# End of the state-space stage of a Mamba and mixture-of-experts layer, written out by groups of 128 tokens

### What does this kernel compute?

```python
# state-space layer
xp, res = split(x @ W_in.T); xc = silu(conv(xp) + conv_b)
B, C, dt = split(xc @ W_x.T); dt = softplus(dt @ W_dt.T + b_dt)
h = exp(A * dt_t) * h + dt_t * B_t * x_t          # a scan over 1024 tokens, for each channel and state
y_t = einsum('bed,bd->be', h, C_t) + D * x_t
y = silu(y + res) @ W_out.T
x = layernorm(x + y)
# router and experts
p = softmax(x @ router_w.T); w, idx = top_k(p, 2); w = w / (w.sum() + 1e-9)
x = layernorm(x + sum_k w_k * expert[idx_k](x))   # expert: gelu(x @ w1.T + b1) @ w2.T + b2
```

### What does the change do?

The last two iterations are replaced by one function `end()` in each engine's program. Block 7 is finished by groups of 128 tokens, each with a PSUM bank of its own: ScalarE's gating, TensorE's transposes, VectorE's copy (before: ScalarE), the output projection, VectorE's residual and statistics, GpSimd's variance and power, and the normalisation on VectorE (before: ScalarE). Block 7's rows have a buffer of their own, `x_last`. Block 6's rows are turned and its logits computed beside the last scans (iteration 7, steps 13 to 15), and its router runs right after them. Of the twelve weight splits, VectorE does two in between and ten behind the tables; ScalarE does the last four behind its stores of the tails. The expert stage waits for the splits of each expert's weights by a semaphore.

```diff
...
+LAST_BANK = {"logits": 2, "ranks": 3}
...
+        x_last = dt[:, 0].rearrange("p c n -> p (c n)")[:, 0:TT * ROW].rearrange("p (j w) -> p j w", w=ROW)
...
+            for i in range(-2, BLOCKS + 1):
...
+                def end():
+                    for g in (STEPS, STEPS + 1):
+                        piece = piece_of(*divmod(g - 1, STATE))
+                        if piece is not None:
+                            hand_on(piece)
+                    wait_filled(sp, "logits", i - 2)
+                    hold(sp, held_sp)
+                    sp.dma_start(x_tok, d.x_tok[r]).then_inc(xtok_loaded, 16)
+                    sp.wait_ge(turned_in, EC * STEPS)
+                    sp.wait_ge(scan_done, EC * STEPS)
+                    hold(sp, held_sp)
+                    for m in range(W_LOADS):
+                        load_own(m)
+                    sp.wait_ge(sum_done, STEPS)
+                    sp.wait_ge(first_stored, 16 * FIRST_PARTS)
+                    for slot in range(PARTS_RING):
+                        sp.wait_ge(parts_stored[slot], 16 * len(range(slot, PARTED, PARTS_RING)))
+                    hold(sp, held_sp)
+                    for m in range(W_LOADS, W_RING * W_LOADS):
+                        load_own(m)
...
+                def turn_group(j):
+                    pe.wait_ge(ys_done, BLOCKS + j)
+                    for c in range(EC):
+                        last = nc.tensor.transpose(y_ps[:, j, c * P:(c + 1) * P],
+                                                   y_u[:, j, c * P:(c + 1) * P], t.ident[:])
+                    last.then_inc(y_turned, 1)
+
+                def out_group(j):
+                    if j < 2:
+                        pe.wait_ge(m_freed[j], max(count[u, BLOCKS - 2] for u in ("turn0", "turn1", "logits", "ranks")
+                                                   if bank_of(u, BLOCKS - 2) == j))
+                    else:
+                        pe.wait_ge(scan_done, EC * STEPS)
+                    pe.wait_ge(yt_done, BLOCKS + j)
+                    for c in range(EC):
+                        last = nc.tensor.matmul(group_bank(j)[:, 0:DIM], tmp[:, j, c * P:(c + 1) * P], t.w_out[:, c, :],
+                                                start=(c == 0), stop=(c == EC - 1))
+                    last.then_inc(out_done, 1)
+
+                def turn_rows(j):
+                    pe.wait_ge(x1_done, TT * (BLOCKS - 1) + j + 1)
+                    for k in range(KC):
+                        last = nc.tensor.transpose(group_bank(j)[:, DIM + k * P:DIM + (k + 1) * P],
+                                                   x_last[:, j, k * P:(k + 1) * P], t.ident[:])
+                    last.then_inc(x_turned, 1)
+
+                def end():
+                    for k in range(4 * STATE):
+                        if SUM_AT[k] >= 4 * STATE:
+                            sum_states(r, k)
+                    ranks()
+                    turn_group(0)
+                    turn_group(1)
+                    out_group(0)
+                    turn_group(2)
+                    out_group(1)
+                    turn_group(3)
+                    out_group(2)
+                    turn_rows(0)
+                    out_group(3)
+                    turn_rows(1)
+                    logits(0, r)
+                    turn_rows(2)
+                    logits(1, r)
+                    turn_rows(3)
+                    logits(2, r)
+                    logits(3, r)
+                    ranks(r)
+                if i == BLOCKS:
...
+                    if i == BLOCKS - 1:
+                        if at in ((13, 2), (13, 3)):
+                            turn(q - 2, r)
+                        if n == 15:
+                            logits(q, r)
...
+                def y_silu_group(j):
+                    act.wait_ge(sum_done, STEPS)
+                    nc.scalar.activation(y_u[:, j, :], y_ps[:, j, :], ACT.Silu).then_inc(ys_done, 1)
+
+                def copy_rows(j):
+                    act.wait_ge(x_turned, j + 1)
+                    nc.scalar.copy(x1_t[:, j].rearrange("p k q -> p (k q)"), group_bank(j)[:, DIM:2 * DIM])\
+                        .then_inc(x_copied, 1)
+
+                def end():
+                    router_exp()
+                    for j in range(TT):
+                        y_silu_group(j)
+                    nc.scalar.activation(var[:, TT:TT + 1], t.ones[:, 0:1], ACT.Exp)
+                    own_high(0)
+                    own_high(1)
+                    copy_rows(0)
+                    copy_rows(1)
+                    own_high(2)
+                    copy_rows(2)
+                    copy_rows(3)
+                    router_exp(r)
+                    for m in range(3, 2 * W_LOADS):
+                        own_high(m)
+                if i == BLOCKS:
...
+                    if i == BLOCKS - 1 and n >= 14:
+                        turned_out(n - 14, r)
...
-                    if i == BLOCKS and n == 0:
-                        for m in range(W_LOADS):
-                            own_high(m)
-                    if i == BLOCKS and OWN_AT <= n < OWN_AT + 8:
-                        own_high(n - OWN_AT + W_LOADS)
...
             store_tails(act, range(EXPERTS // 2, EXPERTS))
+            for m in range(2 * W_LOADS, W_RING * W_LOADS):
+                own_high(m)
...
+                def copy_group(j):
+                    dve.wait_ge(y_turned, BLOCKS + j)
+                    nc.vector.tensor_copy(tmp[:, j, :], y_ps[:, j, :]).then_inc(yt_done, 1)
+
+                def add_group(j):
+                    dve.wait_ge(out_done, j + 1)
+                    if j == 0:
+                        dve.wait_ge(xtok_loaded, 16 * BLOCKS)
+                    nc.vector.tensor_tensor(x_last[:, j, 0:DIM], group_bank(j)[:, 0:DIM], x_tok[:, j, :], ALU.add)\
+                        .then_inc(out_added, 1)
+                    dve.wait_ge(out_added, j + 1)
+                    nc.vector.bn_stats(stats[:, j, :], x_last[:, j, 0:DIM]).then_inc(stats_done, 1)
+                    dve.wait_ge(stats_done, TT * (BLOCKS - 1) + j + 1)
+                    if j == 0:
+                        dve.wait_ge(x1_done, TT * (BLOCKS - 1))
+                    hold(dve, held_dve)
+                    nc.vector.bn_aggr(mv[:, j, :], stats[:, j, :]).then_inc(norm_chain, 1)
+
+                def norm_group(j):
+                    dve.wait_ge(rstd_done, 4 * (BLOCKS - 1) + 2 * j + 2)
+                    nc.vector.tensor_scalar(x_last[:, j, 0:DIM], x_last[:, j, 0:DIM], mv[:, j, 0:1], rstd[:, j:j + 1],
+                                            ALU.subtract, ALU.mult).then_inc(x1_done, 1)
+
+                def end():
+                    router_pick()
+                    router_rank()
+                    router_sum()
+                    copy_group(0)
+                    router_invert()
+                    copy_group(1)
+                    router_place()
+                    copy_group(2)
+                    add_group(0)
+                    copy_group(3)
+                    add_group(1)
+                    norm_group(0)
+                    own_low(0)
+                    add_group(2)
+                    norm_group(1)
+                    add_group(3)
+                    norm_group(2)
+                    norm_group(3)
+                    own_low(1)
+                    router_pick(r)
+                    router_rank(r)
+                    router_sum(r)
+                    router_invert(r)
+                    router_place(r)
+                if i == BLOCKS:
...
-                        if i == BLOCKS and at == (0, 3):
-                            for m in range(W_LOADS):
-                                own_low(m)
-                        if i == BLOCKS and OWN_AT <= n < OWN_AT + 8 and q == 3:
-                            own_low(n - OWN_AT + W_LOADS)
...
-                dve.wait_ge(w_low, W_RING * W_LOADS)
...
             tables()
+            for m in range(2, W_RING * W_LOADS):
+                own_low(m)
...
+                def rstd_group(j):
+                    pool.wait_ge(norm_chain, BLOCKS + j)
+                    nc.gpsimd.tensor_scalar(var[:, j:j + 1], mv[:, j, 1:2], EPS, None, ALU.add).then_inc(rstd_done, 1)
+                    pool.wait_ge(rstd_done, 4 * (BLOCKS - 1) + 2 * j + 1)
+                    nc.gpsimd.tensor_tensor(rstd[:, j:j + 1], var[:, j:j + 1], t.minus_half[:, j:j + 1], ALU.pow)\
+                        .then_inc(rstd_done, 1)
+
+                def end():
+                    times_c(STEPS - 1, 1)
+                    router_member()
+                    router_shift()
+                    for m in range(1, 4):
+                        send_rows(BLOCKS - 3, m)
+                    router_den()
+                    router_spread()
+                    router_weigh()
+                    for j in range(TT):
+                        send_rows(BLOCKS - 3, 4 + j)
+                        rstd_group(j)
                     pool.wait_ge(sum_done, STEPS)
```

(89 more changed lines are left out.)

26 lines of the change are left out of this document (8 added, 18 removed).

### Where does the old version spend its time?

One profiled execution on the slowest core, in us unless ns is written; L12 is line 12 of the kernel. 1 busy time (PEld: TensorE's weight loads), 2 busy tenths in 40 slices (PEclk: granted clock), 3 DMA queues, 4 the chain that ended last, 5 costly groups with the idle time before them and its releaser, 6 DMA issues. The chain is left out here.

```text
span 1568.3 us, 29228 instructions
## 1 busy us (share of the span) xinstructions
PE 1347.3 (86%) x8828; PEld 1122.9 (72%) x8829; DVE 1149.2 (73%) x2000; ACT 1016.9 (65%) x1369; POOL 1035.3 (66%) x977
## 2 busy tenths in 40 slices
PE   5698898998998998997997995279999999999960
PEld 1377677677677777676776784269999999998860
DVE  5778888888988878888887894446666666665547
ACT  4898988979978978978987864133333333333324
POOL 3478778769877878878889994534444444444326
PEclk7699999999999999999999996589999999999985
DMA  7012222212322222222222326231442612411017
GB/s 258 26 51 88 68 85 85 85 62 76 108 78 74 93 78 78 89 84 76 88 69 87 97 81 209 82 102 37 162 164 87 217 61 65 137 40 38 28 63 276
DMA packets 85568, 150.12 MB, mean 96 GB/s; under 512 B 11042, under 2 KB 34210, under 8 KB 85476
## 3 DMA queue, kind: packets, MB, share of 16 engines
q1 hardware_dynamic: 70228, 116.39, 23.3%
q0 software_dynamic: 9888, 27.29, 5.3%
q10 hardware_dynamic: 5360, 5.26, 1.0%
HBM read 104.45 MB, written 44.45 MB: 95 GB/s over the span
## 5 line engine op out<-in xcount | busy, mean ns | idle before, releaser
L1161 POOL TENSOR_TENSOR arena<-arena 128x1024 f32<-128x1024 f32 x256 | 604.0, 2371 | 34.4 <-DVE arena L900 18.3
L435 PE MATMUL d_ps<-ident,arena 128*128 128x128 f32 x2048 | 330.9, 286 | 60.8 <-DVE arena L900 59.2
L435 PEld LDWEIGHTS d_ps<-ident,arena 128*128 128x128 f32 x2048 | 248.1, 147 | 180.4 <-issue 89.0
L900 DVE TENSOR_TENSOR_SCAN arena<-arena,carry,d_ps 128x512 f32<-128x512 f32 x256 | 316.1, 1268 | 52.4 <-PE d_ps L435 51.2
L900 DVE TENSOR_TENSOR_SCAN arena<-arena,d_ps 128x512 f32<-128x512 f32 x256 | 301.7, 1208 | 62.4 <-PE d_ps L435 59.8
L667 ACT ACTIVATE arena<-u_tok,b_tok 128x512 f32<-128x512 f32 x508 | 324.7, 714 | 4.2 <-PE d_ps L435 2.5
L448 PE MATMUL y_ps<-ident,arena 128*128 128x128 f32 x2048 | 302.2, 278 | 7.7 <-POOL arena L1161 7.7
L1463 ACT ACTIVATE h_t<-ht_ps 128x512 f32<-128x512 f32 x142 | 84.4, 595 | 296.8 <-PE ht_ps L1518 296.8
L685 ACT ACTIVATE arena<-dt,neg_a 128x2048 f32<-128x2048 f32 x128 | 255.6, 1997 | 2.3 <-DVE neg_a L1085 1.1
L448 PEld LDWEIGHTS y_ps<-ident,arena 128*128 128x128 f32 x2048 | 243.9, 144 | 9.3 <-POOL arena L1161 9.3
L1528 PEld LDWEIGHTS y_ps<-arena,h_parts 128*128 128x128 f32 x1704 | 213.6, 192 | 10.0 <-issue 5.1
(11 more groups left out here) (184 smaller groups left out, 1689.2 us busy)
## 6 DMA issues: line engine op xcount, KB each, us to landing
arena<-c_rows SPq DMA_DIRECT2D x128, 256.0 KB, 3.4
arena<-weight_parts SPq DMA_DIRECT2D x20, 1024.0 KB, 5.4
weight_parts<-arena SPq DMA_DIRECT2D x64, 256.0 KB, 3.8
xg<-expert_rows POOLq DMA_DIRECT2D x71, 130.0 KB, 2.4
arena<-in_pieces SPq DMA_DIRECT2D x16, 512.0 KB, 8.2
arena<-in_pieces SPq DMA_DIRECT2D x64, 128.0 KB, 3.6
arena<-expert_out SPq DMA_DIRECT2D x16, 512.0 KB, 10.7
weight_parts<-arena SPq DMA_DIRECT2D x4, 1024.0 KB, 4.9
```

Of the source, the lines that this page charges most:

```text
L435: last = nc.tensor.matmul(d_ps[:, c % 2, j * P:(j + 1) * P], ub[:, g % U_RING, j, c * P:(c + 1) * P], t.ident[:], start=True, stop=True, i ...
L900: nc.vector.tensor_tensor_scan(h[:, g % H_RING, c, :], decay[:, g % D_RING, c, :], d_ps[:, c % 2, :], 0.0 if i % 2 == 0 else carry[:, n, c ...
L1161: nc.gpsimd.tensor_tensor(h[:, g % H_RING, lo:hi, :], h[:, g % H_RING, lo:hi, :], c_row[:, g % C_RING:g % C_RING + 1, :].broadcast_to([P, ...
```

### What were the times without the change?

| | |
|---|---|
| median of 3 runs | 1568.96 us (1565.77 to 1577.48) |
| the profiled execution's own time | 1569.94 us |
| its span in the trace | 1568.3 us |
| mean granted TensorE clock, of full speed | 0.927 |
| busy share: TensorE matmul, VectorE, ScalarE, GpSimd | 86%, 73%, 65%, 66% |
| last scan ends | 946.7 us from the start of the span |
| first matmul of the expert stage that uses weights (L1503) | 1028.70 us |

### Faster or slower?

Run time went down by 1.5%.

| | before | after |
|---|---|---|
| median | 1568.86 us (1565.77 to 1577.48, 4 runs) | 1545.94 us (1543.85 to 1547.86, 4 runs) |
| ratio, 95% interval | | 0.9848 (0.9811 to 0.9884) |
| the profiled execution's own time | 1569.94 us | 1544.33 us |
| its span in the trace | 1568.3 us | 1542.7 us |
| mean granted TensorE clock, of full speed | 0.927 | 0.935 |

The median fell by 22.9 us, the interval allows about 18 to 30. Forecast were 1544.5 us and a range of 1537 to 1553.

What follows compares the result with a forecast made beforehand. Bound by one chain of waits, no engine full; GpSimd's remaining queue (29 + 6.5 + some 5 us, 2 us waits) ends at 992.5 instead of 1018.86, 26 us less; nearly all of 25 us reaches the end: 1544.5 us, between 1537 and 1553.

Steps and rivals of the forecast that it cites:

- Where the time is bound: Whole kernel before the change: no engine full, one chain of waits from the last scan to the first expert tile.
- What cannot be removed: GpSimd after its last product at 949.76: its queue ends near 990.5, with 2 us of waits 992.5 instead of 1018.86.
- The terms of that sum: GpSimd's queue: 23 row stores 29 us, four variance and power pairs 6.5 us, two blocks' small router operations some 5 us.
- The ten subtractions behind the tables: VectorE behind the tables: ten weight subtractions, 11.6 us, hide in the gap before the first expert operation but for 1 to 2 us.
- The way to the other side: Two routers: six small VectorE conversions stuck beside GpSimd cost 31 us against the 25, about 1575; slower overall given 0.03.
- The sizes together: GpSimd's last store 26 us earlier, 1 to 2 us lost on VectorE, experts unchanged, nearly all of 25 us reaching the end.

### Why was the prediction right, and which step of it was not?

The prediction was 1544.5 us, and 1545.94 us was measured. The main cause of the gain is that the chain of waits between the end of GpSimd's last product (its last multiplication for the scans) and the first expert operation became 22.3 us shorter (77.08 us before, 54.80 us after), while what lies behind it kept its length (541.5 and 541.7 us). All of this was won ahead of block 7's statistics: the first ones were ready 10.9 us behind the product instead of 34.1, so 23.3 us earlier, and from there to the last row store took 36.2 us instead of 35.0. Three parts of the change share in it: gating without the weight casts ahead of it, block 6's router beside the last scans, and four groups that overlap. The other moves (copy and normalisation to VectorE, most subtractions behind the tables) were not undone one by one, and what each brings is not shown.

- *Where the time is bound.* The prediction read one chain from the last scan to the first expert tile in the kernel before, with no engine full. Right. Each of the three parts, undone alone in the changed kernel, lengthened that chain: groups in step (each stage waiting for all four groups of the stage ahead) by 15.4 us, the casts ahead of the gating by 9.7 us, block 6's router behind the scans by 7.7 us. The sum, 32.8 us, is more than the 22.3 us that all brought, as the delays overlap: the last two both hold up the gating, by 8.6 and 8.1 us. Done alone in the kernel before, the move of the casts brought the gating forward by 6.05 us and the end by 2.2 us only, because the residual then waited 3.30 us for block 7's input rows: their load came behind the weight loads, and needs a buffer that block 6's router, not yet moved, still held.
- *What cannot be removed: this step failed.* The prediction took GpSimd's queue (23 row stores, four pairs of variance and power, two routers' small work, 42.7 us with 2 us of waits) as full from the last product on, and as what sets the end. For the first 11.0 us it is not full: it holds four stores and small operations there, is busy for 5.8 us and then stands idle for 3.45 us until the first group's statistics come. Up to there the chain through gating, transposes, projection and statistics sets the time. Two runs show it: with the gating held up by the casts, the first variance (GpSimd's first operation on these statistics) came 9.2 us later and the chain up to the first expert operation was 9.7 us longer, and with the same work but the groups in step, GpSimd stood idle for 11.68 us and the chain was 15.4 us longer. Three more stores in this part, 3.8 us of work, moved the end by 2.0 us. From the first variance on the prediction's picture holds: 19 stores and the rest of the queue take 36.1 us with one wait of 1.70 us, and 35.9 to 36.1 us in the three runs in which the casts, block 6's router or three more stores delayed its start. The chain ahead of it happened to be only a little longer than the queue's first work, which the prediction did not work out, so it was partly luck that a sum of the queue with 2 us of waits came near.
- *The terms of that sum.* A store was forecast at 0.96 us and 0.30 us to the next, right for most, but five of 23 took 1.21 to 1.97 us, three of these beside a subtraction of VectorE. A pair of variance and power took 0.8 us, and 1.8 us beside a subtraction, 4.3 us in all where 6.5 were forecast. Waits were taken as 2 us and were over 5. From the product to the last store the sum was 4.3 us too short (47.0 against 42.7 us).
- *The ten subtractions behind the tables.* Forecast was a loss of 1 to 2 us at the first expert operation, because they would end after it could start. They ended 1.79 us before it. They cost about as much in another way: they held up the last two stores by 1.0 us each (0.96 us each when the ten subtractions were cut to one column of 1024), about 1.3 us at the first expert operation.
- *The way to the other side.* The risk named was that six of VectorE's small conversions in the two routers get stuck beside GpSimd for 5.16 us each. Of the eight in these routers one took 1.64 us, beside GpSimd's last product and ending with it; the others took 0.16 to 0.23 us, when GpSimd was issuing stores or idle. The 128x8 one that took 5.16 us before stands ahead of the last scan, and took 4.47 us in the changed kernel.
- *The sizes together.* The last store was forecast 26 us earlier; from the product it came 22.1 us earlier. No loss came behind it on VectorE, where 1 to 2 us were forecast. The gain of the median was 22.9 us where 24.4 was forecast.

### What carries over to other kernels?

At a change of stage, look first for what stands ahead of the chain's leader in its own engine's program: casts that wait for loads, or a load queued behind twelve others, hold up everything behind them. Test the parts of such a change together and one by one, since the first delay that is taken away may only uncover the next (6.05 us at the gating, 2.2 us at the end). And add up an engine's queue as a lower bound only, and work out beside it when each input reaches it: here the queue set the last 36.1 us up to the last store, and the chain to its first late input the 11.0 us ahead of them.

### What did the runs show of the hardware?

- VectorE's subtraction with both inputs in SBUF holds up some of GpSimd's operations: a 128x1 addition took 1.27 us instead of 0.24, an indirect store 1.96 us instead of 0.97, and with the subtractions cut to one column of 1024 0.96 us again. Plain loads that GpSimd issued beside the same subtractions took 0.55 to 0.61 us and were not held. The Trainium skill, page "SBUF — State Buffer", section "Who interferes with whom", states that a VectorE instruction with two SBUF inputs contends with a GpSimd instruction that reads SBUF, and that issue order decides who blocks. The trace agrees: the operations held, by about 1 us each beside subtractions of 1.14 to 1.22 us, read data or positions in SBUF, and all began after a subtraction had begun; the store that was issued 0.05 us ahead of the first of the ten took 0.97 us.
- With the groups overlapping TensorE's clock also rose sooner. TensorE was busy without a break from the last sums on, and the granted clock rose from 0.50 through 0.88 to 1.00 within three stretches of 6 us; with each stage waiting for all four groups, and so pauses between the stages, it stayed at 0.50 in the first two and was 0.54 in the third. The moment is not fixed: it rose 6 to 8 us behind GpSimd's last product in this trace, 10 us behind it with the ten later subtractions cut, where TensorE had the same work up to there, and 16 to 18 us behind it with the groups in step. Eight matmuls of the projection took 1.89 us at full clock and 3.75 us at half.
